# A macaron block (FFN, RWKV attention, FFN): products of the first FFN in two PSUM banks, one late-scaled step, another order on VectorE

**Profile.** The page is one execution under the profiler, slowest core; times in us unless marked ns, Lnnn a source line. Parts: engine busy times, 40 slices in busy tenths (PEclk is TensorE's granted clock), DMA queues, the critical chain, the costliest instruction groups (busy, mean ns, idle before and its releaser), DMA issues.

```text
span 130.7 us, 2337 instructions; the slowest of 8 cores (129.5 to 130.7 us)
## 1 busy us (share of the span) xinstructions
PE 120.6 (92%) x860; PEld 111.6 (85%) x860; DVE 85.9 (66%) x169; ACT 62.2 (48%) x115; POOL 42.5 (33%) x50
## 2 busy tenths in 40 slices
PE   5969999997999999998988999996879999999992
PEld 5949999996899999998986899884679888888991
DVE  0675999789966696658567699997363674430441
ACT  3545666595446663564398869600017223131220
POOL 4010000556236423433652268968100031232200
PEclk9995999999999999999999999999999999999999
DMA  4999974565687427993000000000000000000001
GB/s 98 179 295 285 337 217 95 124 267 164 168 233 215 131 75 212 223 315 130 0 0 0 0 0 0 5 3 0 0 3 0 5 0 0 0 0 0 5 0 40
DMA packets 4187, 12.50 MB, mean 96 GB/s; under 512 B 592, under 2 KB 1232, under 8 KB 4048
## 3 DMA queue, kind: packets, MB, share of 16 engines
q1 hardware_dynamic: 3888, 12.19, 32.5%
q10 hardware_dynamic: 288, 0.16, 0.4%
HBM read 12.22 MB, written 0.13 MB: 94 GB/s over the span
## 4 chain that ended last, share of the span: by engine, by line
PE 70%; DVE 10%; POOL 7%; DMA 5%; issue 4%; ACT 3%; SPq 0%; DVEq 0%; POOLq 0%; ACTq 0%
PE Y L1025 7%; PE Y L1027 6%; PE Y L1026 6%; PE G L1025 5%; DMA raw<-in_w 5%; PE G L1082 5%; PE G L1026 5%; PE U L1082 4%; PE G L1027 4%; PE U L1025 4%; PE U L1026 4%; PE U L1027 4%; POOL raw L421 4%; DVE w_lo L707 3%; PE G L1086 2%
## 5 line engine op out<-in xcount | busy, mean ns | idle before, releaser
L721 DVE TENSOR_TENSOR inter<-sil,U 128x512 f32<-128x512 f32 (+2 forms) x21 | 13.2, 628 | 20.9 <-POOL sil L385 14.2
L707 DVE TENSOR_TENSOR w_lo<-raw,w_hi 128x1024 fp32r<-128x1024 f32 (+2 forms) x21 | 24.0, 1157 | 1.4 <-ACT w_hi L496 1.3
L503 ACT ACTIVATE sil<-G 128x512 f32<-128x512 f32 (+2 forms) x21 | 11.5, 550 | 25.7 <-PE G L1027 16.4
L1025 PE MATMUL Y<-w_hi,turned_sb 128*128 128x256 f32 x75 | 21.9, 292 | 0.9 <-DVE w_lo L707 0.4
L1026 PE MATMUL Y<-w_hi,turned_sb 128*128 128x256 f32 x75 | 20.9, 279 | 0.0
L1027 PE MATMUL Y<-w_lo,turned_sb 128*128 128x256 f32 x75 | 20.9, 279 | 0.0
L385 POOL TENSOR_TENSOR sil<-sil,cb 128x512 f32<-128x512 f32 (+1 forms) x9 | 13.6, 1515 | 20.8 <-ACT sil L503 20.8
L496 ACT CAST w_hi<-raw 128x1024 fp32r<-128x1024 f32 (+2 forms) x20 | 18.9, 963 | 1.2 <-DMA raw<-in_w 1.1
L1025 PEld LDWEIGHTS Y<-w_hi,turned_sb 128*128 128x128 f32 x75 | 14.2, 189 | 1.9 <-issue 1.0
L1025 PE MATMUL G<-h_hi,w_hi 128*128 128x256 f32 x48 | 14.2, 297 | 0.7 <-DVE w_lo L707 0.7
L385 POOL TENSOR_TENSOR sil<-sil,comb 128x512 f32<-128x512 f32 (+1 forms) x5 | 5.4, 1079 | 27.0 <-DVE comb L822 14.7
(11 more groups left out here) (178 smaller groups left out, 266.4 us busy)
## 6 DMA issues: line engine op xcount, KB each, us to landing
raw<-in_w SPq DMA_DIRECT2D x15, 512.0 KB, 5.1
aw<-in_aw SPq DMA_DIRECT2D x1, 1280.0 KB, 10.7
raw<-in_w SPq DMA_DIRECT2D x3, 384.0 KB, 6.7
raw<-in_w SPq DMA_DIRECT2D x3, 256.0 KB, 4.6
cst<-in_consts SPq DMA_DIRECT2D x1, 514.5 KB, 7.3
x<-in_x ACTq DMA_DIRECT2D x1, 128.0 KB, 3.1
x<-in_x SPq DMA_DIRECT2D x1, 128.0 KB, 2.9
power_t<-in_decay_rows SPq DMA_DIRECT2D x1, 128.0 KB, 7.2
```

What stands on the lines that cost most here:

```text
L503: nc.scalar.activation(sil[:, s % SR, 0:n], G[s % 2][:, 0:n], ACT.Silu).then_inc(sil_done, 1)
L707: nc.vector.tensor_tensor(piece(w_lo, i), raw[:, i % RAW, 0:n], piece(w_hi, i).bitcast(F32), ALU.subtract).then_inc(lo_done, 1)
L721: nc.vector.tensor_tensor(inter[:, s % NR, 0:n], sil[:, s % SR, 0:n], U[s % 2][:, 0:n], ALU.mult).then_inc(inter_done, 1)
L1025: nc.tensor.matmul(out, m_h, w_h, start=first, stop=False)
```

**Starting point.**

| what | before |
|---|---|
| time, median of 3 (lowest to highest) | 132.66 us (132.63 to 132.72) |
| profiled execution: time; span of its slowest core | 132.58 us; 130.7 us |
| TensorE matmul busy | 120.6 us, 92% of the span |
| VectorE busy | 85.9 us, 66% |
| ScalarE busy; GpSimd busy | 62.2 us; 42.5 us |
| chain that ended last: TensorE, VectorE, GpSimd | 70%, 10%, 7% |
| product (L721), 21 times | 628 ns mean |
| low half of a weight piece (L707), 21 times | 1157 ns mean |
| low half of a step (L747), 14 times | 764 ns mean |
| GpSimd's scale in the first FFN (L385), 9 times | 1515 ns mean |

**Task.**

```python
x = x + 0.5 * ffn(layernorm(x))          # first FFN: 256 tokens on each core
x = x + attention(layernorm(x))          # RWKV attention
x = x + 0.5 * ffn(layernorm(x))          # second FFN: 128 tokens on each core

def ffn(hs):                             # H=256, I=176, E=16 experts, 2 shared
    scores = sigmoid(hs @ gate_weight.T)
    # bias added, best 2 of 4 groups, best 6 experts, weights normalised, times 2.5 -> comb (tokens x E)
    for e in range(E):
        g = hs @ gate_proj[e].T
        u = hs @ up_proj[e].T
        inter = silu(g) * u
        out = out + comb[:, e:e+1] * (inter @ down_proj[e].T)
    sg, su = hs @ shared_gate_w.T, hs @ shared_up_w.T
    return out + silu(sg) * su @ shared_down_w.T
```

**Change tried.** The product of a step of the first FFN is written to the PSUM bank T[s % 2] and no longer to one of three SBUF slots; both halves of it are read from there. `inter` remains for the second FFN and takes the place of the attention's state and products in `raw`. Only step 2 is late-scaled; steps 3 and 4 have `sil` scaled by GpSimd before the product. In VectorE's list product 0 stands before the routing and the low half of weight piece 3 after the first operation of the routing (both stood behind its `beaten` operation), `scale_first` stands before product 3, and the low half of piece 7 before product 4.

```diff
-LATE = (2, 3, 4)
+LATE = (2,)
...
+        inter = flat[:, 0:NR * WIDE].rearrange("p (r w) -> p r w", r=NR)
...
-        inter = sb("inter", [P, NR, WIDE])
...
+        def inter_of(s):
+
+            if s < STEPS_1:
+                return T[s % 2][:, 0:width(s)]
+            return inter[:, s % NR, 0:width(s)]
...
-                pool.wait_ge(inter_done if s in LATE else sil_done, s + 1)
+                pool.wait_ge(sil_done, s + 1)
                 n = width(s)
-                by = inter[:, s % NR, 0:n] if s in LATE else sil[:, s % SR, 0:n]
+                by = sil[:, s % SR, 0:n]
...
                 if s == LATE[0]:
                     act.wait_ge(first_scaled, 1)
-                elif s in LATE:
-                    act.wait_ge(scaled_done, scaled_before(s) + 1)
                 elif s < STEPS_1:
                     act.wait_ge(inter_done, s + 1)
...
-                src = inter[:, s % NR, 0:n] if s < STEPS_1 else T[s % 2][:, 0:n]
+                src = T[s % 2][:, 0:n]
                 nc.scalar.copy(it_hi[:, s % TR, 0:n], src).then_inc(it_hi_done, 1)
...
-                elif s >= NR:
-                    dve.wait_ge(it_lo_done, s - NR + 1)
+                elif 2 <= s < STEPS_1:
+                    dve.wait_ge(it_lo_done, s - 1)
+                if s == 1:
+
+                    dve.wait_ge(score_done, 1)
+                if s == LATE[0] + 1:
+
+                    dve.wait_ge(cb_done, 1)
                 n = width(s)
-                nc.vector.tensor_tensor(inter[:, s % NR, 0:n], sil[:, s % SR, 0:n], U[s % 2][:, 0:n],
+                nc.vector.tensor_tensor(inter_of(s), sil[:, s % SR, 0:n], U[s % 2][:, 0:n],
                                         ALU.mult).then_inc(inter_done, 1)
...
-            def route(again, midway, later):
+            def route(again, early, midway, later):
...
                                                     op0=ALU.mult, op1=ALU.add))
+                early()
                 so_far()
...
-
-            def first_product():
-                product(0)
-                piece_low(3)
-
-            route(False, first_product, lambda: product(1))
+            product(0)
+            route(False, lambda: piece_low(3), lambda: None, lambda: product(1))
             it_low(0)
             it_low(1)
             piece_low(4)
             product(2)
             piece_low(5)
             piece_low(6)
+            scale_first()
             product(3)
-            scale_first()
             it_low(2)
+            piece_low(7)
             product(4)
-            piece_low(7)
             it_low(3)
             piece_low(8)
             product(5)
...
-            route(True, lambda: product(STEPS_1), first_steps)
+            route(True, lambda: None, lambda: product(STEPS_1), first_steps)
```

More of the change, by code:

```diff
@@ L180, in macaron @@
         products = [in_raw((UB * K, P)) for _ in range(2)]
+        inter = flat[:, 0:NR * WIDE].rearrange("p (r w) -> p r w", r=NR)
+        assert NR * WIDE <= 2 * UB * K * P + 2 * UB * K * P
         ha = in_raw((K, SEQ + 1))
@@ L736, in scale_first @@
                 dve.wait_ge(inter_done, s + 1)
-                by = inter[:, s % NR, 0:width(s)].rearrange("p (t n) -> p t n", n=SEQ)
+                by = inter_of(s).rearrange("p (t n) -> p t n", n=SEQ)
                 weight = cb.unsqueeze(1).broadcast_to([P, len(PAIRS[s]), SEQ])
```

**Estimate beforehand.** TensorE, nearly gapless in the first FFN from 13 us on, was taken as the bound, so only its waits counted. Plus 1.4, minus 0.7, made plus 0.7 us: 133.4 us, range 132.6 to 134.1.

**Outcome.** The kernel now needs 1.5% less time.

The changed kernel takes 130.61 us (130.53 to 130.78) against 132.64 us (132.47 to 132.72) for the kernel before: a ratio of 0.985, interval 0.9825 to 0.987. It is 2.0 us faster, where 0.7 us slower was forecast.

The account below looks back on a forecast made before the run.

Parts of the forecast that it names:

- plus 1.4 us at down 0: First FFN, down 0: VectorE's early wait and routing put before piece 4 start it 1.2 to 1.6 us later.
- minus 0.7 us at steps 3 to 6: VectorE beside GpSimd's scaling, 28 to 32 us: some 1.1 us of TensorE's idle time could vanish, only 0.7 us credited.
- What lies behind the first FFN: After step 6 the shift was to stay to the end, with the second FFN left as it was.
- The strongest other way: VectorE's early delay only 1.1 us, waits to step 6 and contention vanish, 0.4 us more: 132.2 us; chance of faster 0.13.

**Why the prediction was wrong.**

The forecast was 133.4 us (132.6 to 134.1), 0.7 us slower; the kernel takes 130.61 us, 2.0 us faster.

**The main cause of the gain.** In the kernel before, GpSimd's scaling of steps 3, 4 and 5 and VectorE's low halves were in each other's way. A VectorE operation whose two inputs both lie in SBUF and a GpSimd operation that reads SBUF ran one after the other, never at once: three low halves took 1.02, 1.79 and 2.31 us where they take 0.68, 0.68 and 1.22 us alone. In the changed kernel no low half there is drawn out, and the stretch from the routing weights to product 6 is 1.37 us shorter on every core. On core 5 that is 2.54 us of drawing out gone, less 1.12 us more of waiting on VectorE, 1.4 us in all.

The mechanism was shown by adding to the changed kernel one GpSimd product of 1.05 us that nothing needs: the low half of piece 8 went from 1.22 to 2.10 us and the stretch grew by 0.9 us. A memset of 1.32 us in the same place, which reads nothing, left both as they were, and that kernel took 131.15 us against 132.0 us with the product. A low half of a step with one input in PSUM took 0.68 us beside GpSimd's scaling. The Trainium skill states the same rule (SBUF — State Buffer, section "Who interferes with whom"): a VectorE (DVE) instruction with two SBUF inputs contends with a GpSimd instruction that reads SBUF, not with one that only writes it, and the lock is exclusive, the issue order deciding who is blocked. The trace agrees: 2.10 us beside the product, 1.22 us beside the memset.

**The step that failed first: plus 1.4 us at down 0.** The prediction said that VectorE, free at 12.69 us, would wait for U of step 0 until 13.90 us once product 0 stood ahead of the routing. Those figures came from core 6 alone, the slowest core, where the granted clock was 0.50, the 1.2 GHz level, from 10 to 13 us (matmuls 0.21 us apart; 0.11 to 0.12 us later). The granted clock stands third from the end of a line; first core 6, then core 2 with its last matmul of up 0:

```profile
10.00:13.00 3.00, 3.00 (x15) 2.74 (x14) 1.64 (x4) 1.80 (x3) 0.00 (x0) 0.50 0.95 286
```

```profile
10.00:13.00 3.00, 3.00 (x26) 2.84 (x26) 1.58 (x5) 2.77 (x5) 0.00 (x0) 1.00 0.96 300
12.02 0.28 PE L1027 MATMUL U<-h_lo,w_hi 128*128 128x256 f32 x1
```

On the other seven cores U of step 0 was complete by 12.4 us, and in the changed kernel, on core 5, product 0 ran at 12.39 us with no wait. Down 0 started at 20.57 us, where core 6 of the kernel before had 20.68 us. With product 0 and the low half of piece 3 alone put back behind the routing's ninth operation the kernel took 130.68 us: that part of the change is worth nothing. The mechanism is real on a core with the late clock: in the kernel with the extra memset one such core waited 1.26 us at product 0 and had a span of 130.3 us, against 127.9 to 128.9 us for the others. In the kernel before, the same late clock cost core 6 next to nothing (130.7 us beside 130.6 us on core 5). So the new order makes the kernel sensitive to it, and none of the four runs of the changed kernel had such a core. One core's clock was taken for the kernel's order.

**The second step: minus 0.7 us at steps 3 to 6.** The prediction saw that the low half of piece 8 took 2.31 us beside GpSimd, and where; the sign was right. It was mis-sized: 1.37 us measured on VectorE. At most 1.1 us of TensorE's idle time was taken to be there, and that much did go: from down 0 to gate 6 the kernel before took 11.97 us (20.68 to 32.65 us) and the changed one 10.90 us (20.57 to 31.47 us). But a third of it was to be lost again, because products 3 and 4 would wait for the scaling (they do: 0.75 and 1.19 us) and pieces would still meet it (piece 7 does, but there GpSimd is held back, not VectorE). What was not read is that the two engines alternate, so that moving one start by a few tenths decides whether a low half is held back. In the changed kernel the low half of piece 7 starts at 26.25 us and the scaling at 26.44 us; the scaling waits, product 4 waits for it, and TensorE stays busy for all of the 12.40 us from 20.6 to 33 us. With the products back in SBUF the scaling starts first, the same low half takes 2.33 us, and the kernel takes 131.75 us.

**The parts are not additive.** Against 130.61 us, undoing one part gives 131.75 us (products back in SBUF), 133.22 us (three late steps) and 135.87 us (`scale_first` behind product 3 and piece 7 behind product 4 again). The products in PSUM alone, put into the kernel before, gave 131.89 us against 132.43 us, with nothing won in the contended stretch. With one late step and the old order, product 4 waits for GpSimd ahead of piece 7, and down 2 stood idle for 2.94 us: 2.8 us by the order, and up to 2.5 us more on cores whose granted clock fell behind that wait. The prediction had noticed neither this danger nor that the new place of piece 7 removes it.

**What lies behind the first FFN was said to follow unchanged.** From product 6 to product 11 the shift did stay, as the prediction said: 20.7 to 20.8 us in both. Behind that it grew. The attention gave 0.36 us: an idle time of 0.39 us on VectorE ahead of the addition of the attention's result is gone. Three long-met waits put into the kernel before removed it as well (132.17 us against 132.43 us). A further 0.12 us came at the end of the first FFN, where the low half of step 12 (128x256) takes 0.43 us in place of 0.77 us beside GpSimd's last scaling, as the same rule has it. Some 0.2 us of the 2.0 are not placed.

**The strongest other way** that the prediction named, 132.2 us with all waits and the contention gone, had the right mechanism in it, but kept a delay of 1.1 us at down 0 that did not exist.

**What to carry to other kernels.**

Where VectorE and GpSimd work side by side, list which VectorE operations take both inputs from SBUF, and compare their longest and shortest durations at one shape: here a record of 2.31 us beside others of 1.22 us held a wait of 1.1 us for the other engine. One input in PSUM took it away; a start just ahead of GpSimd's moved it to GpSimd, which helps only where GpSimd's result is not urgent. And before a wait is worked out from one core's timeline, look at that core's granted clock and at a second core.

**What the runs showed of the hardware.**

- The exclusion goes both ways and follows who starts first: a GpSimd scaling of 1.30 us took 2.27 us behind a VectorE low half, a VectorE low half of 1.22 us took 2.33 us behind a scaling.
- A VectorE low half with one input in PSUM ran in 0.68 us beside a GpSimd scaling.
- A GpSimd memset of 1.32 us, which reads nothing, left a VectorE low half with both inputs in SBUF at 1.22 us.
- Three waits that were long met, early in VectorE's list, took away an idle time of 0.39 us some 70 us later.
- After TensorE had stood idle for 2.94 us in the kernel with the old order, the granted clock averaged 0.59 over the next 4.2 us on core 0, and its stretch to product 6 took 21.6 us in place of the 20.3 us of cores 3 to 5, which had stood idle for 2.95 to 3.15 us and kept the full clock (2.4 GHz).
- A core whose granted clock was 0.50 from 10 to 13 us had its matmuls 0.21 us apart, against 0.11 to 0.12 us at the full clock.
